# Layer 0 reordered: roots ahead of weight parts on GpSimd, token turns spread, folds in other banks, ten empty products

### What is the reference?

```python
# layer 0, cross-attention (one head) on the context: q and k share the context, so n = m = 256
energy = einsum('bnd,bmd->bnm', ctx @ Wq.T + bq, ctx @ Wk.T + bk)
x = x + tanh(g_xattn[0]) * einsum('bln,bmn->blm', layernorm(x), softmax(energy))
# layer 0, feed-forward: 8 experts, 2 of them for each token by sigmoid scores, and a shared one
scores = sigmoid(xn @ gate_w.T);  top_scores, sel_idx = top_k(scores, 2)
x = x + tanh(g_ffn[0]) * (shared(xn) + sum over the two of w2[e] @ (silu(w1[e] @ xs) * (w3[e] @ xs)))   # xs = xn * score
# layer 1: 16 heads over the context (8 key and value heads), then 64 experts, 6 of them for each token
```

### What does the change do?

GpSimd computes the first half's roots before the first weights' low parts. ScalarE makes the first weights' high part earlier and takes the later folds between the token evacuations. TensorE turns the first half of the tokens before the last `attend`, uses other banks for folds 4 to 7, splits the first `up0` around the second turn, and runs ten empty products before the context arrives. VectorE separates the statistics from `x1` and moves the token work, the last fold's copy, and the copy of the turned scores.

```diff
--- before.py
+++ after.py
@@ -52,6 +52,7 @@
 PAST = 8.0 * T
 QK_BANK = (2, 4, 3, 5)
 W_PARTS = 48
+FOLD_BANK = (6, 7, 6, 7, 3, 7, 3, 7)
 TURNED = ((0, 2), (6, 7))
 
 
@@ -458,8 +459,8 @@
             pool.iota(aux[:, :, AUX - 1:AUX], pattern=[[K1 * P, NT], [1, 1]], base=0, channel_multiplier=K1,
                       allow_small_or_imprecise_dtypes=True).then_inc(s_const, 1)
 
-            def inverse_root(k):
-                for half in range(2):
+            def inverse_root(k, halves=(0, 1)):
+                for half in halves:
                     pool.wait_ge(s_ve, 2 * k + half + 1)
                     j = slice(4 * half, 4 * half + 4)
                     pool.tensor_tensor(rstd[:, j], vareps[:, j], neg_half[:, j], ALU.pow).then_inc(s_rstd, 1)
@@ -490,9 +491,10 @@
                 tok = slice(half * 512, half * 512 + 512)
                 pool.tensor_tensor(hbl[par][:, tok], bS[:, half, :], hbh[:, par, tok], ALU.subtract).then_inc(s_hl, 1)
 
+            inverse_root(1, halves=(0,))
             split13(0, 0, 0)
             split2(0, 0, 0)
-            inverse_root(1)
+            inverse_root(1, halves=(1,))
             with pool.Fori(0, 2) as i:
                 for u in range(4):
                     e = 4 * i + u
@@ -612,7 +614,7 @@
 
             def fold_evac(g):
                 act.wait_ge(s_vo, g + 1)
-                copy(vo[:, g, :], bank[6 + g % 2][:, :], s_voE)
+                copy(vo[:, g, :], bank[FOLD_BANK[g]][:, :], s_voE)
 
             def exp0(b):
                 act.wait_ge(s_nm0, b + 1)
@@ -640,6 +642,8 @@
                 elif b == 2:
                     fold_evac(0)
                     fold_evac(1)
+                    act.wait_ge(s_w0[0], 32)
+                    copy(w13h[:, 0, :, :], w13_sb[:, 0, :, :], s_w13h)
                 else:
                     fold_evac(2)
 
@@ -649,14 +653,13 @@
                 act.wait_ge(s_xtV, 2 + half + 1)
                 copy(XBh[:, half, :, :], XT[:, :, half * 512:half * 512 + 512], s_xbh)
 
-            act.wait_ge(s_w0[0], 32)
-            copy(w13h[:, 0, :, :], w13_sb[:, 0, :, :], s_w13h)
             act.wait_ge(s_tA, B)
             copy(w2h[:, 0, :], w2_sb[:, 0, :], s_w2h)
-            for g in range(3, KVH - 1):
-                fold_evac(g)
+            fold_evac(3)
             xt_evac(1, 0)
             x_first(0)
+            for g in range(4, KVH - 1):
+                fold_evac(g)
             xt_evac(1, 1)
             x_first(1)
             act.wait_ge(s_lg, 1)
@@ -870,6 +873,8 @@
                 dve.wait_ge(s_tg, 1)
                 r = X[:, 2 * b:2 * b + 2, :].rearrange("p j d -> p (j d)")
                 dve.scalar_tensor_tensor(r, bank[4 + b % 2][:, :], tg[:, 0:1], r, ALU.mult, ALU.add).then_inc(s_x1, 1)
+
+            def x1_stats(b):
                 dve.wait_ge(s_x1, b + 1)
                 ln_stats(2 * b)
                 ln_stats(2 * b + 1)
@@ -885,20 +890,21 @@
             for b in range(2, B):
                 max0(b)
                 x1(b - 2)
+                x1_stats(b - 2)
                 norm0(b)
             ln_variance(0)
             x1(2)
             ln_scale(1, 0)
+            x1_stats(2)
+            xt_evac(1, 0)
+            dve.wait_ge(s_xbh, 1)
+            dve.tensor_tensor(XBl[:, 0, :, :], XT[:, :, 0:512], XBh[:, 0, :, :], ALU.subtract).then_inc(s_xbl, 1)
             x1(3)
+            x1_stats(3)
             ln_variance(1)
+            ln_scale(1, 1)
             dve.wait_ge(s_vo, KVH)
             dve.tensor_copy(vo[:, 7, :], bank[7][:, :]).then_inc(s_vo7, 1)
-
-
-            xt_evac(1, 0)
-            ln_scale(1, 1)
-            dve.wait_ge(s_xbh, 1)
-            dve.tensor_tensor(XBl[:, 0, :, :], XT[:, :, 0:512], XBh[:, 0, :, :], ALU.subtract).then_inc(s_xbl, 1)
             xt_evac(1, 1)
 
             dve.wait_ge(s_xbh, 2)
@@ -921,12 +927,12 @@
             own.sync()
             own.link(dve.tensor_tensor(eq0[:, 0, :, :], eq0[:, 0, :, :], eq0[:, 1, :, :], ALU.add))
             dve.tensor_tensor(S0[:, :, :], eq0[:, 0, :, :], sc0[:, :, :], ALU.mult).then_inc(s_S0, 1)
-            dve.wait_ge(s_S0t, 1)
-            dve.tensor_copy(S0T[:, :], bank[6][0:NT * E0, 0:P]).then_inc(s_S0s, 1)
             for h in range(2):
                 dve.wait_ge(s_vh, h + 1)
                 dve.tensor_tensor(Vl[:, 2 * h:2 * h + 2, :].rearrange("p b n -> p (b n)"), bank[5 + 2 * h][:, :],
                                   Vh[:, 2 * h:2 * h + 2, :].rearrange("p b n -> p (b n)"), ALU.subtract).then_inc(s_vl, 1)
+            dve.wait_ge(s_S0t, 1)
+            dve.tensor_copy(S0T[:, :], bank[6][0:NT * E0, 0:P]).then_inc(s_S0s, 1)
 
 
             def hidden0(i, u, half, tally, first=False):
@@ -1282,6 +1288,9 @@
                 mm(target, zero16[0:1, 0:P], zero16[0:1, 0:512], start=True, stop=True)
 
 
+            pe.wait_ge(s_zero, 1)
+            for _ in range(10):
+                mm(bank[7][:, :], zero16[:, 0:P], zero16[:, 0:512], start=True, stop=True)
             pe.wait_ge(s_ctx, 48)
             def project_qk(i):
                 mm(bank[QK_BANK[i]][:, :], wqk_sb[:, (i // 2) * C:(i // 2 + 1) * C], ctxT_sb[:, (i % 2) * 512:(i % 2) * 512 + 512],
@@ -1322,7 +1331,7 @@
             def fold(g):
                 if g >= 2:
                     pe.wait_ge(s_voE, g - 1)
-                mm(bank[6 + g % 2][:, :], wvT[:, g, :], vo[:, g, :], start=True, stop=True).then_inc(s_vo, 1)
+                mm(bank[FOLD_BANK[g]][:, :], wvT[:, g, :], vo[:, g, :], start=True, stop=True).then_inc(s_vo, 1)
 
             energy(0)
             energy(1)
@@ -1351,9 +1360,6 @@
             fold(2)
             att_turn(3)
             fold(3)
-            attend(3)
-            for g in range(4, KVH - 1):
-                fold(g)
 
 
 
@@ -1362,18 +1368,19 @@
                 mm(dst, ah, bl, start=False, stop=False, **more)
                 return mm(dst, al, bh, start=False, stop=stop, **more)
 
-            def up0(i, u, half, first=False):
+            def up0(i, u, half, first=False, parts=(0, 1)):
                 e = 4 * i + u
                 if half == 0:
                     pe.wait_ge(s_w13l, e + 1)
                 if not first:
                     pe.wait_ge(s_h0, 2 * e + half - 1)
-                for a in range(2):
+                for a in parts:
                     for c in range(KD):
                         w = slice(a * H0, (a + 1) * H0)
                         last = mm3(bank[2 * half + a][:, :], w13h[:, u % 2, c, w], w13l[:, u % 2, c, w],
                                    XBh[:, half, c, :], XBl[:, half, c, :], start=(c == 0), stop=(c == KD - 1))
-                last.then_inc(s_ab, 1)
+                if 1 in parts:
+                    last.then_inc(s_ab, 1)
 
             def down0(e, half, u):
                 pe.wait_ge(s_hl, 2 * e + half + 1)
@@ -1396,16 +1403,22 @@
                 return last
 
             pe.wait_ge(s_x1, 3)
-            pe.wait_ge(s_voE, KVH - 1)
+            pe.wait_ge(s_voE, 3)
             ln_turn(1, 0)
-            fold(KVH - 1)
+            attend(3)
+            pe.wait_ge(s_atev, B)
+            fold(4)
+            fold(5)
             gates0(0)
+            fold(6)
+            fold(7)
             pe.wait_ge(s_e0, 2 * B)
             pe.wait_ge(s_xbl, 1)
-            up0(0, 0, 0, first=True)
+            up0(0, 0, 0, first=True, parts=(0,))
             pe.wait_ge(s_x1, 4)
             pe.wait_ge(s_vo7, 1)
             ln_turn(1, 1)
+            up0(0, 0, 0, first=True, parts=(1,))
             gates0(1).then_inc(s_lg, 1)
             for h in range(2):
                 for b in range(2 * h, 2 * h + 2):
@@ -1413,7 +1426,7 @@
                         last = turn(bank[5 + 2 * h][:, ((b % 2) * 2 + c) * C:((b % 2) * 2 + c + 1) * C],
                                     ctxT_sb[:, b * S + c * P:b * S + (c + 1) * P], ident[:, :])
                 last.then_inc(s_cn, 1)
-            pe.wait_ge(s_atev, B)
+            pe.wait_ge(s_voE, KVH - 1)
             pe.wait_ge(s_xbl, 2)
             up0(0, 0, 1, first=True)
             pe.wait_ge(s_S0, 1)
```

### What does the profiler show before the change?

One profiled execution on the slowest core, in us unless ns is written; L12 is line 12 of the kernel. 1 busy time (PEld: TensorE's weight loads), 2 busy tenths in 40 slices (PEclk: granted clock), 3 DMA queues, 4 the chain that ended last, 5 costly groups with the idle time before them and its releaser, 6 DMA issues.

```text
span 620.4 us, 12662 instructions
## 1 busy us (share of the span) xinstructions
PE 542.6 (87%) x3499; PEld 473.0 (76%) x3499; DVE 382.1 (62%) x1334; ACT 263.6 (42%) x690; POOL 282.2 (45%) x348
## 2 busy tenths in 40 slices
PE   5787999976999999999999987956898989899927
PEld 2655888866899999999999976446777878787815
DVE  4655855555777777777777777962444444444436
ACT  2633434333777677777767651302222222222200
POOL 5120465541434352534344321107777777777310
PEclk9998899996999999999999997976999999999968
DMA  8621465200101010110100002214787878778557
GB/s 281 221 82 57 120 164 99 72 0 1 40 2 39 2 38 0 38 38 0 38 0 0 1 1 69 61 38 117 231 234 228 237 208 251 232 229 235 164 180 314
DMA packets 46483, 67.64 MB, mean 109 GB/s; under 512 B 8027, under 2 KB 30622, under 8 KB 46449
## 3 DMA queue, kind: packets, MB, share of 16 engines
q1 hardware_dynamic: 40176, 51.87, 27.1%
q0 software_dynamic: 6272, 15.35, 9.0%
HBM read 56.34 MB, written 12.95 MB: 112 GB/s over the span
## 4 chain that ended last, share of the span: by engine, by line
PE 64%; DMA 14%; DVE 11%; issue 5%; ACT 2%; SPq 2%; POOL 1%; DVEq 1%; POOLq 0%; ACTq 0%
PE bank L1361 15%; PE bank L1363 14%; PE bank L1362 14%; DMA y_d<-yw,dest 9%; PE bank L1465 4%; PE bank L1626 4%; PE bank L1617 4%; DMA w_sb<-y_d 2%; DMA w_sb<-in_w 1%; DMA gains<-in_g_ffn 1%; PE bank L1550 1%; DVE yw L1157 1%; DVE lists L1124 1%; DVE V L1125 1%; PE bank L1318 1%
## 5 line engine op out<-in xcount | busy, mean ns | idle before, releaser
L525 POOL TENSOR_SCALAR Pr<-Pr,rs,flag 128x256 f32<-128x256 f32 x128 | 69.9, 556 | 104.7 <-DVE rs L1002 104.6
L721 ACT ACTIVATE Pr<-Sm,nmx 128x256 f32<-128x256 f32 x128 | 64.0, 505 | 33.6 <-DVE nmx L996 33.5
L566 POOL DMA_INDIRECT y_d<-yw,dest x64 | 64.7, 1012 | 29.5 <-DVE dest L1153 13.6
L1626 PE MATMUL bank<-w_sb,hT 88*128 88x256 f32 x256 | 68.3, 389 | 11.3 <-DVE yw L1157 8.1
L791 ACT ACTIVATE hT<-bank 88x256 f32<-88x256 f32 x64 | 24.3, 379 | 123.1 <-PE bank L1617 117.4
L1617 PE MATMUL bank<-gT,w_sb 128*88 128x128 f32 x512 | 69.0, 278 | 5.2 <-DMA w_sb<-in_w 4.0
L1617 PEld LDWEIGHTS bank<-gT,w_sb 128*88 128x88 f32 x512 | 61.5, 160 | 13.9 <-ACT gT L787 6.5
L1626 PEld LDWEIGHTS bank<-w_sb,hT 88*128 88x128 f32 x256 | 43.4, 189 | 21.3 <-ACT hT L791 12.0
L996 DVE CUSTOM_DVE_ANT_0 Sm<-bank,maskb 128x256 f32<-128x256 f32 x128 | 48.7, 419 | 8.3 <-PE bank L1363 8.3
L558 POOL DMA_INDIRECT Sb<-rows_d,idx_now x48 | 46.6, 970 | 14.6 <-issue 12.2
L1157 DVE TENSOR_SCALAR yw<-bank,gate_of 128x256 f32<-128x256 f32 x64 | 30.9, 484 | 26.7 <-PE bank L1626 24.0
(11 more groups left out here) (265 smaller groups left out, 1555.7 us busy)
## 6 DMA issues: line engine op xcount, KB each, us to landing
w_sb<-in_w SPq DMA_DIRECT2D x64, 176.0 KB
w_sb<-in_w SPq DMA_DIRECT2D x64, 160.0 KB
Sb<-score_d SPq DMA_DIRECT2D x8, 512.0 KB, 11.7
work<-y_d SPq DMA_DIRECT2D x4, 768.0 KB, 6.7
wqkv_sb<-in_wqkv SPq DMA_DIRECT2D x8, 320.0 KB, 2.9
w_sb<-in_w SPq DMA_DIRECT2D x9, 256.0 KB, 8.3
work<-in_wo SPq DMA_DIRECT2D x1, 2048.0 KB, 10.6
vo_d<-work SPq DMA_DIRECT2D x1, 2048.0 KB, 7.1
```

The source lines that it names most:

```text
L525: pool.tensor_scalar(Pr[:, p, c, :], Pr[:, p, c, :], rs1[:, p, c:c + 1], flag[:, b:b + 1], ALU.mult, ALU.mult).then_inc(s_P, 1)
L566: pool.indirect_dma_start(y_d, bass.IndirectOffsetOnAxis(ap=dest[u % RING][:, 0:1], axis=0), yw[u % RING][:, :], None, bounds_check=K1 * T ...
L721: act.activation(Pr[:, p, c, :], Sm[:, p, c, :], ACT.Exp, bias=nmx1[:, p, c:c + 1], scale=-1.0, accum_out=sm1[:, p, c:c + 1]).then_inc(s_E, 1)
L1626: last = mm(bank[6 + u % 2][:, 0:D], hT[:, u % 2, c * CAP:(c + 1) * CAP], w2e_sb[:, u % RING, c, :], start=(c == 0), stop=(c == 1))
```

### What were the times without the change?

| | |
|---|---|
| time, median of 3 runs | 621.59 us (620.39 to 623.05) |
| profiled execution: its own time / its span | 622.25 us / 620.4 us |
| TensorE busy (matmul) | 542.6 us, 87% |
| VectorE / ScalarE / GpSimd busy | 382.1 / 263.6 / 282.2 us |
| chain that ended last, by engine | PE 64%, DMA 14%, DVE 11%, issue 5% |
| mean granted TensorE clock | 0.95 |

### What happened to the run time?

Run time went down by 1.2%.

| | before | after |
|---|---|---|
| time, median | 621.35 us (4 runs, 620.39 to 623.05) | 614.00 us (4 runs, 612.82 to 617.65) |
| ratio, 95% interval | | 0.988 (0.984 to 0.992) |
| profiled execution: its own time / its span | 622.25 / 620.4 us | 612.82 / 611.0 us |
| TensorE busy | 542.6 us | 538.5 us |
| mean granted TensorE clock | 0.95 | 0.958 |

The change takes 7.35 us off the median. The profiled pair differs by more, 9.4 us of span; the profiled execution of after is its fastest.

What follows compares the result with a forecast made beforehand. Up to about 66 us one chain of short steps across TensorE, VectorE, ScalarE and GpSimd binds, with TensorE full behind it. 621.6 - 4.6 + 0.5 = 617.5 us; the prediction was 617.3, range 613.8 to 620.6.

Steps and rivals of the forecast that it cites:

- the side: Whole kernel: faster by over 0.5%, chance 0.68; within 0.5%, 0.27; slower, 0.05.
- the main path: Up to about 66 us: earlier roots let the first half's turn start five us earlier, and the second half's gates follow.
- The gates' end: Second half, before the choice of experts: gates done near 48.3 us against 53.6, or 5.3 us earlier.
- The scores' way through HBM: Before layer 0's experts: it ended VectorE's wait at 70.41 us; the scores' copy now stands behind 1.3 us of value splits.
- the choice of experts: Behind the second half's gates: it hangs on their end and moves along with their 5.3 us.
- The forecast 4.6: Gain left of the gates' 5.3 us, with the scores' copy behind 1.3 us of value splits: some 4.6 us.
- The ten empty products: Kernel start: they warm TensorE for the projections, gain nothing; some 3 us idle before the energies may slow the clock, charged 0.5 us.
- later stages may give or take a microsecond: Later stages of the kernel: they may add or remove a microsecond around the sum of 617.5 us.

### Why was the prediction right on the side and the main path, and too small by 3 us?

The measured median of 614.00 us lies in the range of 613.8 to 620.6, near its lower edge; the forecast was 617.3, which is 4.3 us below the 621.6 it set out from, where 7.35 us were measured, or 6.9 in a second measurement (614.95 against 621.86 us).

- **The main cause: TensorE reaches the second half's turn, and so the gates, 4 to 5 us sooner.** Before, the first half's turn (39.49 us) waited for roots that ended at 38.2 and for the copies of seven folds that ended at 39.4. Behind it TensorE ran the first half's gates and all twelve products of the first `up0`, and only then the second turn, 5.65 us after the second half had been scaled. After, the roots end at 33.1, the first turn starts at 35.47, and the second turn comes 0.70 us after the scaling, at 44.95 us instead of 49.80. The end of the gates moved by 4.5 us, and counted from the start of the energies by 4.0 us in one profile and 5.2 in the other.
- **Neither half of the change does it alone.** With the roots alone moved ahead in the old kernel, the turn stayed at 39.45 us, as it waited for seven folds, and the ratio was 0.998 (0.994 to 1.002). With everything but the roots, the last `attend` stood behind a late turn and the second half was scaled 2.4 to 3.6 us later than in the changed kernel; layer 0 ended 1.1 us earlier than before instead of 4.4 to 6.2, and the ratio was 0.995 (0.991 to 0.999), against 0.988 (0.985 to 0.991) for the whole.
- **The gates' end, forecast at 48.3 us.** The prediction laid `x1`, roots, scaling, turn and gates end to end, with roots near 32.3 us and the turn near 34.5. The gates ended at 49.08. The energies ended 0.85 us later than before (15.50 against 14.65 us), which is the 0.8 us missing; this part held.
- **The scores' way through HBM, taken as what decides how much arrives.** It held in part. Four of the eight profiles show TensorE idle, for 0.2 to 3.1 us, until what the scores feed was ready, the second profile of the changed kernel among them (0.45 us). In the first profile pair it did not wait: the scores' product was ready 0.4 us ahead before and 0.7 us ahead after. There the loop began 6.04 us earlier and gave 1.04 us back to its own slower products, so that the end of layer 0 moved by 4.94 us. That this is close to the 4.84 us by which the copy of the scores moved is a coincidence. With products that kept TensorE at the full clock into the loop, the first twelve took 2.9 us instead of 5.3, and TensorE then waited 3.08 us for what the scores feed.
- **A term that the prediction lacked.** It carried the choice of experts along unchanged. But its last step, `S`, took 1.27 us before, held up by a GpSimd instruction that had started 0.07 us earlier, and 0.23 us after, as it now starts 0.13 us ahead of it. Delaying only that GpSimd instruction in the old kernel made the step 0.22 us long and brought the loop forward by 1.07 us. The copy of the scores moved by 4.84 us: 4.5 from the gates and 1.04 from `S`, less 0.7 for its place behind the value splits. The forecast 4.6 (5.3 less 0.7) comes so near because the missing 1.04 us and the 0.8 us too much at the gates nearly cancel. The Trainium skill says in "GPSIMD Engine Reference", Key points, that GpSimd shares its SBUF interfaces with VectorE and contends with instructions that have two SBUF inputs; by that rule, the trace agrees: `S` has two, and `Vl`, which reads one operand from a bank, ran beside GpSimd in its usual 0.6 us.
- **The ten empty products, charged 0.5 us for the idle time behind them.** In the first profile the projections took 2.84 us instead of 5.26 to no avail, since ScalarE starts on them only after the gains, and the energies took 3.40 us instead of 1.99, a loss of 1.4 us. In a second profile of the same kernel the projections stayed at 5.49 us, the energies took 2.15, and almost nothing was lost. Without the empty products the ratio to the old kernel was 0.988 (0.981 to 0.995) in four executions, the same within the intervals: no run shows the 0.5 us, nor that they give anything.
- **The sum's failed step** is "the sum is 621.6 - 4.6 + 0.5 = 617.5; later stages may give or take a microsecond". Layer 0 gave 4.4 us counted from the energies in one profile and 6.2 in the other, where the sum had 4.1 net, and the later stages moved by more than a microsecond. In the first profile pair they gave another 4.3 us: 2.55 us up to layer 1's experts, at a granted clock of 0.96 against 0.94, and 1.75 us in the expert loop. The first differs between executions of one kernel by as much: in the second profile of the changed kernel that stretch took 287.98 us, against 288.01 before. The old kernel with the roots alone ahead had it at 285.4 us, and its median was no better than before.

What stays open: the expert loop took 169.9 to 170.1 us in three profiles with the full change, 171.7 in the single one of the old kernel and in that without the empty products, and 170.4 to 173.0 in the others. Whether these 1 to 2 us belong to the change wasn't settled. They would fill part of the step from layer 0's 4.4 to 6.2 us to the measured 6.9 to 7.35.

Open too is how much of the change was needed. No run turned the second half ahead of the first `up0` in the old kernel with nothing else changed. There the second half was scaled at 44.15 us and the first half's gates ended at 44.86, while the turn came at 49.80; an estimate from these rows is that this one move would bring the turn forward by up to 4.9 us, with the roots and the first turn left where they are. So the runs show that the new order needs the early roots, not that no other order gives the gain without them.

### What carries over to other kernels?

Where two waits end at nearly the same time before one instruction, moving either cause alone leaves it where it is: here 38.2 us for the roots and 39.4 us for the folds' copies. Then ask of the step behind it, too, whether its inputs or its place in the engine's program hold it: the second turn had its inputs 5.65 us before it ran. Lay the new order end to end through all the engines and look for the next long step that starts from its end (here 10.4 to 11.6 us from the end of the scores' copy to their use), since it can take back what a faster start of the loop gives. Check short VectorE steps against the same step elsewhere: a step several times longer than its size asks for may stand behind GpSimd, and a shift of a tenth of a microsecond decides it. And compare the same products between two profiles before an earlier start is put down to the edit: the same twelve took 2.86 and 4.41 us in two kernels with the same order.

### What did the runs show of the hardware?

- A VectorE instruction with both inputs in SBUF that started just behind a GpSimd tensor_tensor did not end before it did: 1.27 to 1.28 us instead of 0.22 to 0.23, in three of the eight profiles; one with an input in PSUM wasn't held (0.6 us each).
- The same ten empty products were followed by projections of 2.84, 4.70, 5.49 and 5.49 us in four executions, after 1.4, 1.1, 1.9 and 3.5 us of idle time; without them the projections took 4.73 to 5.49 us. Whether they bring the full clock differs from run to run. The Trainium skill says of this in "TensorE: Matmul & The Clock Gate", What's actually happening, that the same kernel can show a different number of slow products at its start from run to run; the two profiles of the changed kernel, with 2.84 and 5.49 us, agree.
- With the same 1842 products, a stretch behind layer 0 took 285.5 us in one execution of the changed kernel and 288.0 us in another, with the granted clock at 0.96 and 0.94, and 285.4 to 289.9 us over all eight profiles. A single pair of profiles can't be used to attribute so small a difference.
